# Expert and tile numbers loaded one at a time inside the pair rounds, in place of eight to twelve at once

### What is the reference?

```python
x = x + 0.5 * moe(layernorm(x))          # f = 0
x = x + attn(layernorm(x))
x = x + 0.5 * moe(layernorm(x))          # f = 1

def moe(flat):                           # E = 32 experts, K = 4 of them per token, I = 128
    scores = jnp.sqrt(jax.nn.softplus(flat @ router_w.T))
    _, idx = jax.lax.top_k(scores + expert_bias, K)
    topv = jnp.take_along_axis(scores, idx, axis=1)
    topv = topv / (topv.sum(axis=-1, keepdims=True) + 1e-20)
    probs = jnp.zeros((T, E)).at[jnp.arange(T)[:, None], idx].set(topv)
    for e in range(E):
        g = jnp.clip(flat @ gate_w[e].T, -7, 7)
        u = jnp.clip(flat @ up_w[e].T, -7, 7)
        out += probs[:, e:e + 1] * ((silu(g) * u) @ down_w[e].T)
    return out + clamped_swiglu(flat, shared_gate_w, shared_up_w, shared_down_w)
```

### Which lines change?

The helpers that read `count` numbers ahead of a group of pairs now read one, and each stands beside its use. On TensorE the number of the next pair's expert is read between `gate_up` and `down`; the first pair of a group reads one ahead of `gate_up` and two behind it. Expert numbers pass from pair to pair inside a group, but not between groups. ScalarE reads a tile's number just ahead of `copy_x`, VectorE just ahead of `add_y`. What is computed stays the same.

```diff
--- before.py
+++ after.py
@@ -526,10 +526,10 @@
 
                     return 16 * (f * n_ring + s // XRING + 1)
 
-                def experts_of(at, count):
+                def expert_of(j):
                     return nc.values_load_multi_w_load_instructions(
-                        e_tab[0:1, bass.ds(at, count)], engines=(mybir.EngineType.PE,), min_val=0, max_val=E - 1,
-                        skip_runtime_bounds_check_because="an expert's number is a count of at most E, less one")[1]
+                        e_tab[0:1, bass.ds(j + 2, 1)], engines=(mybir.EngineType.PE,), min_val=0, max_val=E - 1,
+                        skip_runtime_bounds_check_because="an expert's number is a count of at most E, less one")[1][0]
 
                 def gate_up(j, u, e):
 
@@ -554,13 +554,20 @@
 
                 def pairs(at, count, turn):
 
-                    e = experts_of(at, count + 4)
+                    e = {}
                     for v in range(count):
                         turn_hid(at + v, v % 2)
+                        if v == 0:
+                            e[2] = expert_of(at + 2)
                         if turn is not None:
                             turn_x(v, v % XRING, turn + 16 * (v // XRING))
-                        gate_up(at + (v + 2), v % 2, e[4 + v])
-                        down(at + v, v % 2, e[2 + v])
+                        gate_up(at + (v + 2), v % 2, e[v + 2])
+
+                        if v < 2:
+                            e[v] = expert_of(at + v)
+                        if v < count - 1:
+                            e[v + 3] = expert_of(at + (v + 3))
+                        down(at + v, v % 2, e[v])
 
                 def shared_down(f, b):
 
@@ -574,14 +581,14 @@
 
                     pe.wait_ge(experts_in, 2 * GROUP_DONE)
                 pe.wait_ge(pairs_ready, f + 1)
-                e = experts_of(0, 4)
+                e = [expert_of(j) for j in range(2)]
 
                 pe.wait_ge(sh_clipped, 2 * (f + 1))
                 warm(16)
                 for s in range(2):
                     turn_x(s, s, nth(s))
                 for j in range(2):
-                    gate_up(j, j, e[2 + j])
+                    gate_up(j, j, e[j])
 
                     pe.wait_ge(xsT_kept, f * ST + j + 1)
                     turn_x(2 + j, 2 + j, nth(2 + j))
@@ -594,15 +601,15 @@
                 with pe.Fori(TURN_ROUNDS, ROUNDS) as i:
                     pairs(i * UNROLL + PEELED, UNROLL, None)
                 last = NPAIR - 1
-                e = experts_of(last - 2, 8)
+                e = [expert_of(j) for j in (last, last - 2, last - 1)]
                 turn_hid(last - 2, last % 2)
-                gate_up(last, last % 2, e[4])
-                down(last - 2, last % 2, e[2])
+                gate_up(last, last % 2, e[0])
+                down(last - 2, last % 2, e[1])
                 for j in range(last - 1, NPAIR):
                     turn_hid(j, j % 2)
                     if j < last:
                         shared_down(f, 0)
-                    down(j, j % 2, e[j - last + 4])
+                    down(j, j % 2, e[2] if j < last else e[0])
                 for b in range(1, 4):
                     shared_down(f, b)
 
@@ -773,10 +780,10 @@
                     act.wait_ge(xs_turned, s + (f * ST + 1))
                     nc.scalar.copy(xsT_all[:, bass.ds(s, 1)], bank[u][:, 0:D].rearrange("p (a k c) -> p a k c", a=1, k=KD)).then_inc(xsT_kept, 1)
 
-                def tiles_of(at, count):
+                def tile_of(j):
                     return nc.values_load_multi_w_load_instructions(
-                        t_tab[0:1, bass.ds(at, count)], engines=(mybir.EngineType.Activation,), min_val=0, max_val=ST - 1,
-                        skip_runtime_bounds_check_because="a tile's number is a count of at most ST - 1 boundaries")[1]
+                        t_tab[0:1, bass.ds(j + 1, 1)], engines=(mybir.EngineType.Activation,), min_val=0, max_val=ST - 1,
+                        skip_runtime_bounds_check_because="a tile's number is a count of at most ST - 1 boundaries")[1][0]
 
                 def copy_x(kept, u, t):
 
@@ -793,18 +800,18 @@
 
                 def pairs(at, count, keep):
 
-                    t = tiles_of(at + 4, count)
                     for v in range(count):
                         copy_hid(at + v, v % 2)
                         if keep:
                             keep_x(at + (v + 4), v % 2)
-                        copy_x(at + (f * ST + v + 4) if keep else ST * (f + 1), (v + 1) % 2, t[v])
+                        t = tile_of(at + (v + 3))
+                        copy_x(at + (f * ST + v + 4) if keep else ST * (f + 1), (v + 1) % 2, t)
                         silu(at + (v + 2), v % 2)
 
 
                 act.wait_ge(sh_h_ready, 2 * (f + 1))
                 act.wait_ge(pairs_ready, f + 1)
-                t = tiles_of(0, 4)
+                t = [tile_of(1), tile_of(2)]
 
                 act.wait_ge(xs_turned, f * ST + 1)
                 nc.scalar.copy(xsT[:, 0], bank[0][:, 0:D].rearrange("p (k c) -> p k c", k=KD)).then_inc(xsT_copied, 1)
@@ -812,7 +819,7 @@
                 keep_x(1, 1)
                 for j in range(2):
                     keep_x(2 + j, j)
-                    copy_x(f * ST + j + 2, 1 - j, t[2 + j])
+                    copy_x(f * ST + j + 2, 1 - j, t[j])
                     silu(j, j)
                 pairs(0, PEELED, True)
                 with act.Fori(0, TURN_ROUNDS) as i:
@@ -1117,10 +1124,10 @@
                     nc.vector.scalar_tensor_tensor(out=hid[:, u, :], in0=sg[:, u, :], scalar=owned[:, bass.ds(j, 1)], in1=guc[:, u, I:2 * I],
                                                    op0=ALU.mult, op1=ALU.mult).then_inc(hid_ready, 1)
 
-                def tiles_of(at, count):
+                def tile_of(j):
                     return nc.values_load_multi_w_load_instructions(
-                        t_tab[0:1, bass.ds(at, count)], engines=(mybir.EngineType.DVE,), min_val=0, max_val=ST - 1,
-                        skip_runtime_bounds_check_because="a tile's number is a count of at most ST - 1 boundaries")[1]
+                        t_tab[0:1, bass.ds(j + 1, 1)], engines=(mybir.EngineType.DVE,), min_val=0, max_val=ST - 1,
+                        skip_runtime_bounds_check_because="a tile's number is a count of at most ST - 1 boundaries")[1][0]
 
                 def add_y(j, u, t, first=False):
 
@@ -1137,22 +1144,22 @@
 
                 def pairs(at, count, first=False):
 
-                    t = tiles_of(at, count + 4)
                     for v in range(count):
                         clip(at + (v + 2), v % 2)
-                        add_y(at + v, v % 2, t[1 + v], first and v == 0)
+                        t = tile_of(at + v)
+                        add_y(at + v, v % 2, t, first and v == 0)
                         gate(at + (v + 2), v % 2)
 
                 pairs(0, PEELED, f == 0)
                 with dve.Fori(0, ROUNDS) as i:
                     pairs(i * UNROLL + PEELED, UNROLL)
                 last = NPAIR - 1
-                t = tiles_of(last - 2, 4)
                 clip(last, last % 2)
-                add_y(last - 2, last % 2, t[1])
+                t = [tile_of(j) for j in (last - 2, last - 1, last)]
+                add_y(last - 2, last % 2, t[0])
                 gate(last, last % 2)
-                add_y(last - 1, (last - 1) % 2, t[2])
-                add_y(last, last % 2, t[3])
+                add_y(last - 1, (last - 1) % 2, t[1])
+                add_y(last, last % 2, t[2])
 
                 for b in range(4):
                     dve.wait_ge(sh_y_done, 4 * f + b + 1)
```

### Where does the old version spend its time?

How to read it: one execution, slowest core, us unless ns; L and a number is a source line. 1 busy time by engine, 2 the same in 40 slices (tenths; PEclk the granted TensorE clock), 3 DMA queues, 4 the chain that set the end, 5 groups by cost and what they waited for, 6 DMA issues and landing times.

```text
span 459.6 us, 7847 instructions
## 1 busy us (share of the span) xinstructions
PE 383.4 (83%) x2244; PEld 300.2 (65%) x2245; DVE 303.2 (66%) x825; ACT 199.7 (43%) x586; POOL 185.8 (40%) x202
## 2 busy tenths in 40 slices
PE   6995999999999708887999999867899999999900
PEld 6685787887877507353568657736688887777700
DVE  5489466677777659977116506588566767777737
ACT  1305366665545215446523433224366665455321
POOL 4027655523666527451002000125755531666625
PEclk9897699999999958989899999987699999999965
DMA  7973386550222272000000100010222210222284
GB/s 251 404 284 119 88 287 212 165 177 34 82 85 86 81 272 93 1 1 0 0 0 1 46 0 1 1 47 0 81 83 74 82 50 13 88 83 81 92 324 145
DMA packets 19418, 46.14 MB, mean 100 GB/s; under 512 B 3648, under 2 KB 7872, under 8 KB 19392
## 3 DMA queue, kind: packets, MB, share of 16 engines
q1 hardware_dynamic: 13248, 29.03, 18.0%
q0 software_dynamic: 6144, 16.79, 11.2%
HBM read 34.27 MB, written 11.53 MB: 100 GB/s over the span
## 4 chain that ended last, share of the span: by engine, by line
PE 66%; DVE 16%; DMA 5%; issue 5%; POOL 5%; ACT 2%; SPq 0%; DVEq 0%; POOLq 0%; ACTq 0%
PE bank L538 25%; PE bank L552 12%; PE bank L653 6%; PE bank L660 5%; DVE x_tok L1173 4%; PE bank L632 4%; PE bank L547 4%; PE bank L522 3%; DMA arena<-y_rows 3%; POOL arena L372 3%; PE bank L434 3%; DVE arena L996 2%; DMA arena<-n_rows,x_row 1%; DVE arena L1197 1%; PE bank L455 1%
## 5 line engine op out<-in xcount | busy, mean ns | idle before, releaser
L538 PE MATMUL bank<-w_gu,arena 128*128 x504 | 133.6, 389 | 0.2 <-ACT arena L784 0.2
L538 PEld LDWEIGHTS bank<-w_gu,arena 128*128 128x128 f32 x504 | 87.6, 194 | 11.7 <-ACT arena L784 1.0
L389 POOL DMA_INDIRECT y_rows<-arena,y_row x64 | 62.3, 973 | 62.5 <-DVE arena L1131 59.7
L381 POOL DMA_INDIRECT arena<-n_rows,x_row x64 | 62.1, 971 | 45.1 <-PE bank L522 38.5
L1111 DVE TENSOR_SCALAR arena<-bank 128x256 f32<-128x256 f32 x126 | 53.5, 425 | 38.8 <-PE bank L538 36.7
L1131 DVE SCALAR_TENSOR_TENSOR arena<-arena,again,bank 128x256 f32 x126 | 60.5, 480 | 25.4 <-PE bank L552 24.1
L552 PE MATMUL bank<-w_d,arena 128*128 x252 | 75.4, 381 | 0.7 <-ACT arena L788 0.7
L792 ACT ACTIVATE arena<-arena 128x128 f32<-128x128 f32 x126 | 39.0, 310 | 75.4 <-DVE arena L1111 75.2
L434 PE MATMUL bank<-upper,ones 128*128 128x128 bf16 x506 | 38.1, 246 | 20.0 <-DVE var_eps L1191 15.0
L362 POOL TENSOR_TENSOR rstd<-var_eps,neg_half 128x4 f32<-128x4 f32 (+1 forms) x11 | 11.6, 1060 | 104.1 <-DVE var_eps L964 92.2
L552 PEld LDWEIGHTS bank<-w_d,arena 128*128 128x128 f32 x252 | 47.5, 190 | 8.5 <-ACT arena L788 2.2
(11 more groups left out here) (154 smaller groups left out, 481.9 us busy)
## 6 DMA issues: line engine op xcount, KB each, us to landing
w_gu<-in_wgu SPq DMA_DIRECT2D x16, 512.0 KB, 6.5
arena<-y_rows SPq DMA_DIRECT2D x16, 512.0 KB, 5.5
w_d<-in_wd SPq DMA_DIRECT2D x16, 256.0 KB, 7.4
n_rows<-n_tok SPq DMA_DIRECT2D x4, 512.0 KB, 5.9
w_sq<-in_wsq SPq DMA_DIRECT2D x5, 256.0 KB, 2.7
x_tok<-in_x SPq DMA_DIRECT2D x2, 512.0 KB, 4.1
arena<-n_rows,x_row POOLq DMA_INDIRECT x64, 2.8
w_key<-in_wkey SPq DMA_DIRECT2D x2, 512.0 KB, 3.7
```

Source lines behind the costliest of these rows:

```text
L381: nc.gpsimd.indirect_dma_start(out=xs[:, s % XRING, :], out_offset=None, in_=n_dram, in_offset=bass.IndirectOffsetOnAxis(ap=x_row[:, s:s + ...
L389: nc.gpsimd.indirect_dma_start(out=y_dram, out_offset=bass.IndirectOffsetOnAxis(ap=y_row[:, s:s + 1], axis=0), in_=y_all[:, s, :], in_offs ...
L538: mm = pe.matmul(bank[2 + u][:, 0:2 * I], xsT[:, u, k, :], w_gu[:, bass.ds(e, 1), k, :], start=(k == 0), stop=(k == KD - 1))
```

### How fast was the old version?

| what | us |
|---|---|
| median time of 3 runs | 463.0 |
| the profiled execution: its time | 461.38 |
| the profiled execution: its span | 459.6 |
| TensorE matmul busy | 383.4 (83%) |
| VectorE, ScalarE, GpSimd busy | 303.2, 199.7, 185.8 |
| TensorE's share of the chain that ended last | 66% |
| one pair on the chain: in rounds that turn tiles, in the others | 1.63, 1.41 |
| TensorE idle ahead of `turn_hid` (L547) with "issue" as its end | 9.2 in 16 places, longest 0.9 |
| granted TensorE clock from 54 to 150 us and from 340 to 434 us (the pairs) | 1.00 |

### Did it help?

New time over old: 1.0025, so close to no change.

The changed kernel takes 463.08 us (median of 20 runs, 461.73 to 464.35), the kernel before 461.94 us in its 20 runs (458.8 to 464.39). The ratio is 1.0025 with a 95% interval of 1.0013 to 1.0037: 1.15 us slower, where 10.5 us faster had been forecast, from a kernel before put at 463.0 us. The profiled execution has a span of 461.0 us where before had 459.6.

The account below looks back on a forecast made before the run. TensorE was taken to bound the kernel inside groups, with 15 to 16 us lost between them. With 3 to 6 us staying, the net gain was 9 to 13, put at 10.5: 452.5 us, 447 to 461 in 8 of 10 cases.

Parts of the forecast that it names:

- Where the kernel pauses: TensorE between groups of pairs: idle 0.6 us with turned tiles, 0.8 to 0.9 without; 15 to 16 us lost in two blocks.
- What stays at a boundary: Between groups: branch, one read ahead of gate_up, three around the first pair; 0.2 to 0.4 us, 16 times, 3 to 6 us.
- That the reads elsewhere hide: TensorE's read behind gate_up (about 0.9 us), ScalarE's within 0.4 us of room, VectorE's in its wait for down: no cost.
- The slower side: Reads at 0.55 us each make ScalarE's copy 0.15 us late in 126 pairs: 19 us lost against 12, 470 us; chance 0.08.

### Why was the prediction wrong?

**Where the kernel pauses: right.** The forecast took the idle time of TensorE between groups of pairs (0.6 us in rounds that turn tiles, 0.8 to 0.9 us in the others, 15 to 16 us in all with the slow restart) for the block read and the loop's branch, all of it on the chain. The trace of the kernel before shows both: at the end of one round TensorE's queue has a branch of 0.21 us and then the read, from 114.3 us on, of 1.05 us, and `turn_hid` follows at 115.53.

**What stays at a boundary: this is the step that failed.** The forecast left 0.2 to 0.4 us a boundary for the branch, one read ahead of `gate_up` and the reads around the first pair, 3 to 6 us in all. Measured, one single read takes 0.30 us and the register operation for its entry 0.05 us, and the first pair of a group has three, one between `turn_hid` and `gate_up`, two between `gate_up` and `down`. In rounds without turned tiles, in place of one pause of 0.9 us ahead of `turn_hid`, there are, at most boundaries, two of 0.2 to 0.3 us behind it, and each costs a further 0.26 us, since the matmul behind it finds no weights loaded: 1.0 us at the boundary whose rows are shown, where the kernel before lost 1.15, and up to 1.3 at others. In rounds with turned tiles 0.4 to 0.6 us are lost instead of 0.6 to 0.9. Only the branch is hidden now. Up to the last three pairs of a block, 28 pairs at 1.63 us and 32 at 1.41 would take 90.8 us; the kernel before took 97.78 and 97.47 us in its two blocks, the changed one 97.63 and 97.26. So 13.4 us stay of 13.7, where the forecast left 3 to 6.

**That the reads elsewhere hide: true for TensorE, not for the other two.** With the single reads on TensorE alone a pair inside a round took 1.41 us as before. The forecast gave ScalarE's copy of the next tile 0.4 us of room, for a read that turned out to take 0.28 us and a register operation of 0.05. With the changed reads of ScalarE and VectorE alone, and TensorE as before, a pair in the later part of a round took 1.44 to 1.50 us instead of 1.41, and the kernel was 2.9 us slower (ratio 1.0062, 1.0035 to 1.0089). The sum had no term for this, nor for the end of a block, where VectorE makes three reads between `clip` and `add_y`: 1.04 us idle, the last `turn_hid` of the block 0.6 us later, and the last row write 0.7 us later, both counted from the last group's first `turn_hid`.

**The main cause.** What TensorE gained by dropping the block read it pays again in single reads and restarts in the first pair of each group, and ScalarE and VectorE lose a little on top. With TensorE's part of the change alone the two runs of 63 pairs took 0.2 us less than before in the profile, with the same two pauses behind `turn_hid` as the whole change. The time of that run, 459.97 us, is 2.2 us less than before (ratio 0.9952, 0.9932 to 0.9971), but its executions had a higher granted clock, 0.920 to 0.926 where the kernel before had 0.913 to 0.926, and at an equal clock the times do not differ (at 0.920, 461.0 us and 460.8 to 461.3). The part of the other two costs 2.9 us by itself; the whole change measures 1.15. In its profile the pairs up to the last three of a block gain 0.15 and 0.21 us in the two blocks, and the last three lose 0.60 and 0.62, where VectorE's three reads stand. With these reads and TensorE's three of the same place joined, the last three pairs took 0.60 and 0.47 us less, and the kernel 462.09 us, 1 us under the changed one, which by itself is not clear of noise. That the reads in the first pairs set the pauses was shown from both sides. With four numbers in one read ahead of `gate_up`, which took 1.01 us, `gate_up` came 0.82 us later and the kernel took 468.68 us, 5.6 us more than the changed one. With the first pairs' numbers read on TensorE in two instructions of four, each from an entry that is a multiple of four and 0.34 us long, the second pause went and the kernel took 458.27 us, 4.8 us less than the changed one (ratio to before 0.9936, 0.9919 to 0.9952).

**The slower side.** The forecast's way to a slower kernel, a large fixed cost of a read, was the right thing to fear, at a wrong price and in part in a wrong place. It put 0.55 us on each read and the harm on ScalarE's copy in 126 pairs; a read is 0.30 us. On TensorE the reads in the first pairs eat the gain. ScalarE and VectorE are late as feared, but by less than 0.1 us a pair, in the later pairs of a block's last three rounds, and by 0.6 us at its end.

**What stays open.** In which shares the 2.9 us fall to ScalarE and to VectorE was not run. The two parts taken alone do not add up to the whole: -0.2 and +2.5 us in the pairs of the profiles, +0.9 for both. One reason is in the trace: with TensorE's part alone, ScalarE's block read of eight, 0.55 us, lies on the chain at the first round without turned tiles, which then takes 12.17 us instead of the 11.74 of the whole change. In the profiles the start of the pairs differs by 1.4 us in the first block, with a granted clock of 0.54 before and 1.00 after from 50 to 54 us; the second block has it partly the other way round, 0.88 from 329 to 334 us before and 0.62 after. Whether the change has a part in this clock was not shown.

### What carries over to other kernels?

Before a block read of table entries is split, look up in the trace what one read instruction costs beside the block (here 0.30 us against 0.85 for twelve), and count how many single ones fall where the queue has no work stored ahead: here two short pauses, each with its restart, cost about what the long one had. Spread them only over places with more room than a read on every engine that makes them; and try fours that start at a multiple of four, which here cost hardly more than one number. Before a small difference in time is put down to an edit, look whether it lies in the stretch that was edited, and compare executions with the same granted clock.

### What was not expected of the hardware?

- The time of a read into registers goes by how its entries lie and not by their count alone: one number 0.30 us, four from a multiple of four 0.34 us, eight 0.55 us, twelve 0.85 us, but four from two entries off such a multiple 1.01 us, and three from entry 61 or 62 0.90 to 1.03 us. For fours the start of the group decides, as the two runs differ in it. That the rest goes by about 0.28 us for each aligned four and about 0.3 us for each number where the group isn't aligned is an estimate from these sizes, and not all of them fit: TensorE's eight numbers took 0.59 and 0.60 us from entry 0 and 0.78 from entry 60. Not explained either: twelve numbers took 0.85 us up to the first round without turned tiles and 0.90 to 1.08 us in the three behind it, and TensorE's first read of the first block took longer than its like in the second (four numbers, 0.52 and 0.34 us).
- A pause of TensorE costs more than its length: behind one of 0.17 to 0.19 us the four matmuls of `gate_up` took 1.12 us on the chain instead of 0.86, and the two of `down` 0.69 instead of 0.43.
- The loop's branch, 0.21 us, with the register operations around it is wholly hidden when nothing stands between it and `turn_hid`: from pair to pair 1.41 us across the end of a round in the run with TensorE's part alone, as inside a round.
